# Dense experts: a second chunk raised ahead of the gate transposes, first low halves made ahead of the gate copies

## The diff under test

On PE, chunk 1 is raised before the gates are transposed, and the first step leaves that raise out; to do so, the first pair of experts is unrolled on PE (`opening`) and its loop starts at the second pair. On DVE, chunk 0's low halves come before the copies of the gates. ACT and POOL run the same instructions in the same order.

```diff
-def over_experts_loop(eng, n_experts, body):
+def over_experts_loop(eng, n_experts, body, opening=None):
     if n_experts > 2:
-        with eng.Fori(0, n_experts // 2 - 1) as ep:
+        if opening:
+            opening(0, False)
+        with eng.Fori(1 if opening else 0, n_experts // 2 - 1) as ep:
             body(ep, False)
         body(n_experts // 2 - 1, True)
     else:
-        body(0, True)
+        (opening or body)(0, True)
...
-    def body(ep, last):
+    def body(ep, last, raised=0):
         steps = steps_of(ep, n_experts)
         for step in steps:
-            if not (last and step == steps[-1]):
+            if not (last and step == steps[-1]) and not (raised and step == steps[0]):
                 up(*next_step(*step))
             down(*step)
             _, i, c = step
             widen_tensor(pe, g, r, ep * 2 + (i + first_gate), c, r.sem[f"copied{c % 2}"], turn(*step))

+    def opening(ep, last):
+        body(ep, last, raised=1)
+
     up(0, 0, 0)
+    up(0, 0, 1)
     turn_gates_tensor(pe, g, r)
-    over_experts_loop(pe, n_experts, body)
+    over_experts_loop(pe, n_experts, body, opening)
...
     router_vector(dve, g, r, kind, where)
+    split_lo(0, 0, 0)
     turn_gates_vector(dve, g, r)
-    split_lo(0, 0, 0)
     over_experts_loop(dve, n_experts, body)
```

## What the kernel has to compute

```python
def _L0_ffn_ref(tgt, Wr, br, W1, b1, W2, b2, gamma, beta):   # E=8, D=128, F=512
    logits = jnp.einsum('bsd,ed->bse', tgt, Wr) + br
    top_v, top_i = jax.lax.top_k(logits, 2)
    top_w = jax.nn.softmax(top_v, axis=-1)
    router_w = jnp.sum(jax.nn.one_hot(top_i, n_exp) * top_w[..., None], axis=-2)
    h = jax.nn.relu(jnp.einsum('bsd,efd->bsef', tgt, W1) + b1)
    o = jnp.einsum('bsef,edf->bsed', h, W2) + b2
    tgt2 = jnp.einsum('bsed,bse->bsd', o, router_w)
    return _layer_norm(tgt + tgt2, gamma, beta)

def _L3_ffn_ref(x, Wr, W1, b1, W2, b2):                      # eid = 7, one expert
    probs = jax.nn.softmax(xf @ Wr.T, axis=-1)
    h = jax.nn.gelu(xf @ W1[eid] + b1[eid], approximate=False)
    y = (h @ W2[eid] + b2[eid]) * probs[:, eid:eid + 1]
```

## Where the time went without the edit

| what | before |
|---|---|
| time, median of 3 runs | 1326.41 us (1326.27 to 1329.45) |
| profiled execution: its own time, its span | 1324.8 us, 1322.9 us |
| PE, DVE, ACT, POOL busy, share of span | 87%, 68%, 53%, 32% |
| PE busy in 282 to 290, 290 to 330, 330 to 380, 380 to 430 us (layer 0's experts) | 8.00, 40.00, 50.00, 50.00 us |
| low halves of the dense experts (L677), mean of 144 | 863 ns on DVE |
| copies of the transposed gates (L459), two per router | 674 ns on DVE (median) |

### One profiled run, no edit

One profiled execution on the slowest core, in us unless ns is written; L12 is line 12 of the kernel. 1 busy time (PEld: TensorE's weight loads), 2 busy tenths in 40 slices (PEclk: granted clock), 3 DMA queues, 4 the chain that ended last, 5 costly groups with the idle time before them and its releaser, 6 DMA issues. The chain is left out here.

```text
span 1322.9 us, 22089 instructions
## 1 busy us (share of the span) xinstructions
PE 1157.4 (87%) x7658; PEld 830.4 (63%) x7702; DVE 898.0 (68%) x1732; ACT 700.8 (53%) x1283; POOL 420.2 (32%) x454
## 2 busy tenths in 40 slices
PE   4999999779999927999689789984999999899977
PEld 3878787657777714554555455654677777546655
DVE  3687788578888883332578844655888888845646
ACT  3766666357787712232356534543555556345545
POOL 3423233223343230000235515642222232235521
PEclk9999999879999967999689979995999999999969
DMA  5000000011010000000000000001000000000001
GB/s 171 2 1 2 1 1 2 0 35 33 16 32 0 1 10 0 1 1 1 18 13 18 6 15 1 3 2 52 17 18 17 17 17 1 13 1 2 2 17 32
DMA packets 16600, 19.59 MB, mean 15 GB/s; under 512 B 6784, under 2 KB 12800, under 8 KB 16512
## 3 DMA queue, kind: packets, MB, share of 16 engines
q1 hardware_dynamic: 15792, 16.25, 4.2%
q10 hardware_dynamic: 720, 2.16, 0.5%
HBM read 17.36 MB, written 1.05 MB: 14 GB/s over the span
## 5 line engine op out<-in xcount | busy, mean ns | idle before, releaser
L1030 DVE TENSOR_TENSOR f_h_lo<-f_h,f_h_hi 128x512 fp32r<-128x512 f32 x128 | 124.6, 974 | 21.5 <-ACT f_h_hi L963 18.4
L677 DVE TENSOR_TENSOR f_h_lo<-f_h,f_h_hi 128x512 fp32r<-128x512 f32 x144 | 118.4, 863 | 25.5 <-ACT f_h_hi L656 25.2
L1880 DVE TENSOR_REDUCE a_top<-psum 128x8 f32<-128x1024 f32 x64 | 78.4, 1225 | 79.2 <-PE psum L1634 79.2
L955 ACT ACTIVATE f_silu<-psum 128x512 f32<-128x512 f32 x128 | 76.1, 594 | 84.8 <-PE psum L69 84.7
L647 ACT ACTIVATE f_h<-psum,f_bias 128x512 f32<-128x512 f32 x144 | 97.7, 687 | 38.3 <-PE psum L69 37.9
L67 PE MATMUL psum<-f_h_hi,f_w_hi 128*128 128x512 f32 (+1 forms) x272 | 109.8, 404 | 5.4 <-DVE f_h_lo L1030 4.6
L1773 ACT ACTIVATE a_probs_t<-psum 128x1024 f32<-128x1024 f32 x64 | 65.6, 1024 | 79.1 <-PE psum L1650 79.1
L2048 POOL TENSOR_TENSOR a_probs<-a_probs,a_rden 128x1024 f32<-128x1024 f32 x32 | 60.9, 1902 | 145.0 <-DVE a_rden L2361 145.0
L68 PE MATMUL psum<-f_h_lo,f_w_hi 128*128 128x512 f32 (+1 forms) x272 | 106.8, 393 | 0.0
L69 PE MATMUL psum<-f_h_hi,f_w_lo 128*128 128x512 f32 (+1 forms) x272 | 106.0, 390 | 0.0
L1023 DVE TENSOR_TENSOR f_h<-f_silu,psum 128x512 f32<-128x512 f32 x128 | 87.3, 683 | 25.3 <-ACT f_silu L955 23.8
(11 more groups left out here) (314 smaller groups left out, 3053.0 us busy)
## 6 DMA issues: line engine op xcount, KB each, us to landing
f_raw<-in_f_w SPq DMA_DIRECT2D x9, 514.5 KB, 3.6
f_raw<-in_f_w SPq DMA_DIRECT2D x8, 544.0 KB, 3.5
a_qk<-in_a_w ACTq DMA_DIRECT2D x4, 512.0 KB, 7.3
f_raw<-in_f_w SPq DMA_DIRECT2D x8, 192.0 KB, 2.3
x_rows<-in_x SPq DMA_DIRECT2D x4, 256.0 KB, 9.6
ctxt<-in_ctx_t SPq DMA_DIRECT2D x4, 256.0 KB, 9.1
out_x<-x_rows SPq DMA_DIRECT2D x1, 1024.0 KB, 5.1
a_probs_t<-in_pick_expert SPq DMA_DIRECT2D x1, 512.0 KB, 3.7
```

What stands on the lines that cost most here:

```text
L677: dve.tensor_tensor(m.h_lo[q][:, h], m.h[q][:, h], m.h_hi[q][:, h].bitcast(F32), ALU.subtract).then_inc(s[f"h_lo{q}"], 1)
L955: act.activation(m.silu[k % 2][0:size, :], bank(g, 2 * (k % 2))[0:size, :], ACT.Silu).then_inc(s["silu"], 1)
L1030: dve.tensor_tensor(m.h_lo[q][0:size, h], m.h[q][0:size, h], m.h_hi[q][0:size, h].bitcast(F32), ALU.subtract).then_inc(s[f"h_lo{q}"], 1)
L1880: dve.tensor_reduce(top[b % 2][:, h * 2 * HG:(h + 1) * 2 * HG], bank(g, S_BANK, 2).rearrange("p (h t) -> p h t", t=S), AX.X, ALU.max, nega ...
```

## Expected

PE, with no idle time from 282 to 430 us, was taken to set the end of layer 0's experts. Savings of 1.4 us in layer 0 and 0.2 in layer 3 gave 1326.4 - 1.6 = 1324.8 us, range 1322.9 to 1327.0.

## Timing with the edit

New time over old: 0.9974, so close to no change.

| what | before | after |
|---|---|---|
| median of 22 runs each | 1326.26 us (1321.17 to 1330.16) | 1321.76 us (1319.31 to 1327.41) |
| profiled execution: its own time, its span | 1324.8 us, 1322.9 us | 1319.52 us, 1317.7 us |
| start of the span to layer 0's first raise | 274.31 us | 272.78 us |
| first raise to first lowering, layer 0 | 10.55 us | 9.12 us |
| first lowering to layer 3's first raise | 1000.81 us | 998.13 us |

The ratio is 0.9974, 95% interval 0.9962 to 0.9986: the kernel is faster by 3.4 us, between 1.9 and 5.0.

What follows compares the result with a forecast made beforehand.

Steps and rivals of the forecast that it cites:

- PE is never idle from 282 to 430 us, so what it saves before moves everything behind: Layer 0's experts: PE sets their end, so whatever it saves ahead of them should move everything behind.
- Raising chunk 1 in the hole starts the first lowering 1.4 us sooner: Layer 0, PE's wait for DVE's router: with chunk 1 raised there, lowering starts at 283.44 instead of 284.86 us.
- ACT empties the fourth bank just in time, and DVE's low halves and copies come in time: Layer 0: ACT done at 281.38, PE there about 281.7; DVE's copies by 285.8, needed about 286.2 us; margins thin but positive.
- Layer 3 adds 0.2 us: Layer 3's gate transposes: a wait of at most 0.37 us, little room from ACT, counted as 0.2 us saved.
- A stop for the loop's code, at most to 1333.6 us: PE's unrolled pair and jump back: 4.4 us stopped at each, about 1333.6 us; slower by over 0.3% had chance 0.05.
- The sum, 1.4 + 0.2 = 1.6 us: Whole kernel: layer 0's 1.4 us plus layer 3's 0.2 us saved, about 0.1%, under what counts as a difference.

## Looking back

### Why the forecast had the right mechanism and half the size

The main cause: the change takes away a stop of PE ahead of the gates' transposes in layer 0, where PE sets the pace. The stop costs 1.43 us in the execution that was profiled before the change, and about 2.8 to 3.1 us in executions in which TensorE's clock rises earlier, as then the stop is longer and the clock falls back in it or shortly behind it. With the change the time from the first raise to the first lowering was 9.0 to 9.2 us in all five traces; in the old order it was 10.55, 10.55, 11.95 and 12.09 us, the last with the clock raised ahead on purpose. The measured gain is 3.4 us, between 1.9 and 5.0; the stop accounts for about half of it by the estimate at the end of this section, and the cause of the rest is open.

- *PE is never idle from 282 to 430 us, so what it saves before moves everything behind.* Right. It stands at 8.00, 40.00, 50.00 and 50.00 us busy in the same stretches after, and of the opening's 1.43 us, 1.30 are left at the end of layer 0's experts.
- *Raising chunk 1 in the hole starts the first lowering 1.4 us sooner.* Right for that execution: 10.55 us after the first raise became 9.12.
- *ACT empties the fourth bank just in time, and DVE's low halves and copies come in time.* Right for that execution: no wait for either is among PE's waits after. With the clock raised ahead on purpose PE waited 0.73 us for ACT there. The low halves took 2.49 us for four on DVE, where 0.86 us each had been counted. Both halves of the change are needed: with PE's part alone, PE waited 2.06 us for the first low half and the kernel was 3.2 us slower than before.
- *Layer 3 adds 0.2 us.* Wrong. The 0.37 us ahead of its transposes had been taken for a wait for the router; after the change 0.36 us are still there, as issue. In the traces in which the clock rose alike in layer 3 (3.4 to 3.8 us after its first raise), its first lowering starts 8.44 to 8.54 us after its first raise in the old order (four traces) and 8.49 to 8.50 us in the new (three): nothing is gained there. With the change in layer 0 alone the kernel was 2.1 us faster (interval from 4.6 us faster to 0.4 us slower).
- *A stop for the loop's code, at most to 1333.6 us.* It didn't come. With the pair unrolled on PE but the old order the ratio was 1.0004 (0.9987 to 1.0022).
- *The sum, 1.4 + 0.2 = 1.6 us.* This is the step that failed. It took the idle time of one trace, PE's stop ahead of the transposes, as the price of that hole in every execution, and put everything behind it at no change. The end of the hole is fixed by DVE's router, 6.64 us after the first raise; its beginning is fixed by TensorE's clock, which rose 4.8 us after the first raise in that trace, and 2.9 us after it in two of the nine traces in which nothing was put ahead of the first raise. In one of these two the order was that of before: the hole was 2.24 us, the clock fell in it, and the first lowering started 11.95 us after the first raise (in the other the hole was filled with idle products). With the clock raised ahead of the opening on purpose, the old order and the new differed by 3.07 us there.

The Trainium skill, page "TensorE: Matmul & The Clock Gate", section "Part 1: The HAM clock gate (the "warmup" mystery)", says that one and the same kernel shows a different number of slow products from run to run. The traces agree: in the nine traces that work chunk 0 alike, the rise came between 2.9 and 5.4 us after the first raise, after 6 to 12 products at the lower clock. The same page of the Trainium skill, section "HAM oscillation — how this bites in real kernels", describes a kernel in which PE waits some 3 to 5 us for a DMA again and again and starts each time at the lower clock. Here shorter waits were enough: after stops of 2.06, 2.24 and 2.99 us the granted clock was 0.50, from within the stop of 2.24 us, and from 0.4 us behind the end of the first and 1.5 us behind the end of the last.

What stays open: with an early rise in two traces of nine, the opening is worth about 1.43 + 2/9 x 1.5 = 1.8 us in the mean, an estimate from few traces, at the lower edge of the measured 1.9 to 5.0 us. The traces show where more of the gain lies, but not why. From the end of layer 0's experts to layer 3's first raise both kernels run the same instructions. Without the traces with an added delay, four in the old order took 819.8 to 821.5 us there, and five in which PE raises chunk 1 ahead of the transposes 818.5 to 819.6 us, about 1.3 us less in the mean.

The runs with the change also spend less time at the lower clock, 183.6 against 190.3 us in the mean beside each other, more than the opening shows. Whether the later layers merely meet the clock's changes at other moments, as they begin earlier, isn't settled. Against it: with the kernel before delayed by 1.9 us behind layer 0, the time rose by 2.1 us, and the time at the lower clock stayed at 190.6 us. For it: with the changed kernel delayed by 1.2 us there, the kernel was still 1.6 us faster than before (interval from 4.1 us faster to 1.1 us slower), but its time at the lower clock was 189.2 us again.

### What to carry to other kernels

A hole of PE between two events has two ends, and one of them can hang on the clock, as here: price it at the clock's two levels, not from the one execution that was profiled. Independent work moved into it is worth the idle time, and also the fall of the clock that a longer hole would have brought (the opening of 11.95 us). Where work is moved on one engine, see that the engine that feeds it follows: PE's part alone turned a gain of 3.4 us into a loss of 3.2.

### What the runs showed of the hardware

- In layer 0's opening a stop of PE of 1.4 us left the granted clock at 1.00 (traces of the kernel before and of the unrolled pair alone). Stops of 2.06, 2.24 and 2.99 us were followed by 3 us and more at 0.50; in the first and the last case the products right behind the stop still ran at 1.00.
- Runs of the same kernel before lay between 1319.28 and 1330.42 us. The two profiled executions differed by 1.53 us before the change acts at all, with the same two products at 1.01 and 0.59 us: a change of 2 us in this kernel needs tens of runs, or a trace that is read by stages.
- Seven products whose result is thrown away, put where PE waits 4.4 us for weights, raised the clock earlier. With the change they gave 0.9941 of the time before, in six runs; without it 0.9990 (0.9974 to 1.0006), in twelve.
